# A two-layer graph kernel: sums over 128 lanes in layer one, turned one-hots by comparison in layer two

## What was changed

Layer one works with the nodes on the partitions. The one-hot has 128 columns, one per lane (node number modulo 128); one matrix product per tile, one-hot stationary, gives 128 lanes by 192 sums (weights and weighted rows) where two products of 96 by 64 did before. VectorE adds lanes 0 to 63 and 64 to 127 separately, each half into the slot of 128 nodes that its nodes belong to. The messages are then node-major: `x` is added on VectorE (it is now loaded node by node into `x1`, 384 bytes at a time, in place of a transposed copy), the sum is transposed on TensorE, copied by ScalarE and multiplied by the weights, and `x` is added again before the statistics. The product with the weights plus identity goes. The node stages run up to two groups later.

In layer two the transposed one-hot comes from a comparison on VectorE: the targets of four groups are loaded as rows, repeated over 64 partitions for each half, and compared with the node number that each partition stands for. The transposes on TensorE and the copies on ScalarE go. Edge features are loaded for two groups at once, four such buffers in place of four for one group. The data-dependent slow path is adapted and is not taken with these inputs.

```diff
             for b in range(XP):
-                sp.dma_start(xt[:, b * XN:(b + 1) * XN], x_t[:, b * XN:(b + 1) * XN]).then_inc(s_x[b], 16)
+                sp.dma_start(x1[:, b * XN:(b + 1) * XN, :], x[b * XN * P:(b + 1) * XN * P, :].rearrange(
+                    "(k p) c -> p k c", p=P)).then_inc(s_x[b], 16)
...
-                def load_edges(g):
-                    r, n = g % RE, tiles_of_group(g)
-                    if g >= RE:
-                        sp.wait_ge(s_ee, g - RE + 1)
-                    sp.dma_start(ea[0:D, r, 0:n, :], edge_t[g].rearrange("c (k e) -> c k e", e=P)[:, 0:n, :]
-                                 ).then_inc(s_ea[r], 16)
+                def load_edges(h):
+                    r = h % ES
+                    if h >= ES:
+                        sp.wait_ge(s_ee, EP * (h - ES + 1))
+                    sp.dma_start(ea[0:D, r, :, :, :], edge_t[EP * h:EP * (h + 1)].rearrange(
+                        "g c (k e) -> c g k e", e=P)).then_inc(s_ea[r], 16)
+
+                def load_targets(h):
+                    b = h % 2
+                    if h >= 2:
+                        sp.wait_ge(s_oht, TP * (h - 1))
+                    for half in range(2):
+                        sp.dma_start(dst_row[half * WIN:(half + 1) * WIN, b, :, :].rearrange("p a c -> p (a c)"),
+                                     dst_rows[h, half:half + 1, :].to_broadcast([WIN, TP * 2 * P])
+                                     ).then_inc(s_dr[b], 16)
 
                 def load_queries(g, node):
                     r = g % RE
...
-            def nodes_out(c):
+
+            def turn_merged(c):
                 pe.wait_ge(s_msg, c + 1)
                 if c:
-                    pe.wait_ge(s_norm, c)
+                    pe.wait_ge(s_mt, c)
                 for u in range(tiles_of_chunk(c)):
-                    k = c * CT + u
-                    nc.tensor.matmul(ps_y[:, u, :], mt[:, u * P:(u + 1) * P], w0_sb[:, :], start=True, stop=False)
-                    last = nc.tensor.matmul(ps_y[:, u, :], xt[:, k * P:(k + 1) * P], wi_sb[:, :],
-                                            start=False, stop=True)
+                    last = nc.tensor.transpose(ps_mt[:, u * P:(u + 1) * P], merged[:, u, :], ident[:, :])
+                last.then_inc(s_mtr, 1)
+
+            def nodes_out(c):
+                pe.wait_ge(s_mt, c + 1)
+                if c:
+                    pe.wait_ge(s_yx, c)
+                for u in range(tiles_of_chunk(c)):
+                    last = nc.tensor.matmul(ps_y[:, u, :], mt[:, u * P:(u + 1) * P], w0_sb[:, :], start=True, stop=True)
...
                 def sum_rows(g):
-                    b, r = g % 2, g % RO
+                    b, r, n = g % 2, g % RO, tiles_of_group(g)
                     pe.wait_ge(s_oh, g + 1)
-                    pe.wait_ge(s_exp, g + 1)
+                    pe.wait_ge(s_p, g + 1)
                     if g >= 2:
                         pe.wait_ge(s_add, g - 1)
-                    n = tiles_of_group(g)
-                    for j in range(2):
-                        if j:
-                            pe.wait_ge(s_p, g + 1)
-                        for u in range(n):
-                            last = nc.tensor.matmul(ps_sum0[b][:, j, :], ex[:, b, u, j * D:(j + 1) * D],
-                                                    onehot[:, r, u, :], start=u == 0, stop=u == n - 1)
+                    for u in range(n):
+                        last = nc.tensor.matmul(ps_sum0[b], onehot[:, r, u, :], ex[:, b, u, :],
+                                                start=u == 0, stop=u == n - 1)
                     last.then_inc(s_sum, 1)
...
-                def turn_onehot(g):
-                    pe.wait_ge(s_oh1, g + 1)
-                    if g:
-                        pe.wait_ge(s_oht, g)
-                    for j in range(2):
-                        last = nc.tensor.transpose(
-                            ps_t[:, j * P:(j + 1) * P],
-                            onehot[:, g % RO, 2 * j:2 * j + 2, :].rearrange("p a b -> p (a b)"), ident[:, :])
-                    last.then_inc(s_tr1, 1)
-
                 def sum_values(g):
                     b, n = g % 2, tiles_of_group(g)
+                    pe.wait_ge(s_oh1, g + 1)
                     pe.wait_ge(s_vals, g + 1)
                     if g >= 2:
                         pe.wait_ge(s_add1, g - 1)
                     for u in range(n):
-                        last = nc.tensor.matmul(ps_sum1[b], vals[:, b, u, :], onehot[:, g % RO, u, :],
+                        last = nc.tensor.matmul(ps_sum1[b], vals[:, b, u, :], onehot1[:, g % RO, u, :],
                                                 start=u == 0, stop=u == n - 1)
                     last.then_inc(s_sum1, 1)
 
-                turn_onehot(0)
                 edge_products(0)
                 query_rows(0)
-                turn_onehot(1)
...
+            def copy_merged(c):
+                n = tiles_of_chunk(c) * P
+                act.wait_ge(s_mtr, c + 1)
+                if c:
+                    act.wait_ge(s_y, c)
+                nc.scalar.copy(mt[0:D, 0:n], ps_mt[:, 0:n]).then_inc(s_mt, 1)
...
-                def copy_onehot(g):
-                    act.wait_ge(s_tr1, g + 1)
-                    if g >= 2:
-                        act.wait_ge(s_qe, g - 1)
-                    nc.scalar.copy(onehot_t[:, g % 2, :, :].rearrange("p a b -> p (a b)"), ps_t).then_inc(s_oht, 1)
...
 
-            def make_onehot(g, s):
+            def make_onehot0(g):
                 n = tiles_of_group(g)
-                V.tensor_tensor(onehot[:, g % RO, 0:n, :], iota_w[:, :].unsqueeze(1).to_broadcast([P, n, WIN]),
-                                rel[:, g, 0:n].unsqueeze(2).to_broadcast([P, n, WIN]), ALU.is_equal).then_inc(s, 1)
+                V.tensor_tensor(onehot[:, g % RO, 0:n, :], iota_w[:, :].unsqueeze(1).to_broadcast([P, n, P]),
+                                lane[:, g, 0:n].unsqueeze(2).to_broadcast([P, n, P]), ALU.is_equal).then_inc(s_oh, 1)
+
+            def make_onehot1(g):
+                n = tiles_of_group(g)
+                V.tensor_tensor(onehot1[:, g % RO, 0:n, :], iota_w[:, 0:WIN].unsqueeze(1).to_broadcast([P, n, WIN]),
+                                rel[:, g, 0:n].unsqueeze(2).to_broadcast([P, n, WIN]), ALU.is_equal).then_inc(s_oh1, 1)
...
             def messages(c):
-                o, n = ring(c), tiles_of_chunk(c) * P
+                n = tiles_of_chunk(c)
+                total, weighted = slots(c, n)[:, :, 0:D], slots(c, n)[:, :, D:W0]
+                to = merged[:, 0:n, :]
                 if c:
-                    dve.wait_ge(s_y, c)
-                V.tensor_scalar(mt[0:D, 0:n], sums0[:, 0, o:o + n], TINY, None, ALU.max).then_inc(s_ma, 1)
-                dve.wait_ge(s_ma, 2 * c + 1)
-                V.reciprocal(mt[0:D, 0:n], mt[0:D, 0:n]).then_inc(s_ma, 1)
-                dve.wait_ge(s_ma, 2 * c + 2)
-                V.tensor_tensor(mt[0:D, 0:n], mt[0:D, 0:n], sums0[:, 1, o:o + n], ALU.mult).then_inc(s_msg, 1)
-                dve.wait_ge(s_msg, c + 1)
-                V.memset(sums0[:, :, o:o + n], 0.0).then_inc(s_zero, 1)
+                    dve.wait_ge(s_mtr, c)
+                V.tensor_scalar(to, total, TINY, None, ALU.max).then_inc(s_ma, 1)
+                dve.wait_ge(s_ma, 3 * c + 1)
+                V.reciprocal(to, to).then_inc(s_ma, 1)
+                dve.wait_ge(s_ma, 3 * c + 2)
+                V.tensor_tensor(to, to, weighted, ALU.mult).then_inc(s_ma, 1)
+                dve.wait_ge(s_ma, 3 * c + 3)
+                V.tensor_tensor(to, to, x1[:, c * CT:c * CT + n, :], ALU.add).then_inc(s_msg, 1)
+                V.memset(slots(c, n), 0.0).then_inc(s_zero, 1)
 
...
             def node_stats(c):
                 n = tiles_of_chunk(c)
                 dve.wait_ge(s_y, c + 1)
+                if c:
+                    dve.wait_ge(s_norm, c)
+                V.tensor_tensor(ys[:, 0:n, :], ps_y[:, 0:n, :], x1[:, c * CT:c * CT + n, :], ALU.add).then_inc(s_yx, 1)
+                dve.wait_ge(s_yx, c + 1)
                 for u in range(n):
-                    last = V.bn_stats(bn[:, u, :], ps_y[:, u, :])
...
-                def add_rows(g, at):
+                def add_rows(g, low, high):
                     dve.wait_ge(s_sum, g + 1)
                     if g:
                         dve.wait_ge(s_add, g)
                     else:
                         dve.wait_ge(s_zero, 1)
-                    acc = sums0[:, :, bass.ds(at, WIN)]
-                    V.tensor_tensor(acc, acc, ps_sum0[g % 2], ALU.add).then_inc(s_add, 1)
-
-                def fold_ring(c):
-                    dve.wait_ge(s_add, last_group(c) + 1)
-                    link(V.tensor_tensor(sums0[:, :, 0:WIN], sums0[:, :, 0:WIN], sums0[:, :, RN:SW], ALU.add))
-                    link(V.memset(sums0[:, :, RN:SW], 0.0))
+                    acc = sums0[0:WIN, bass.ds(low, W0)]
```

(128 more changed lines are left out.)

67 lines of the change are left out of this document (34 added, 33 removed).

## What the kernel has to compute

```python
# layer one, per edge (src, dst)
m = relu(x[src]) + 1e-7
ex = exp(m - segment_max(m, dst)[dst])
msg = segment_sum(ex / segment_sum(ex, dst)[dst] * m, dst)
x = layernorm(x + (x + msg) @ W + b)
# layer two
Q, K, V = x @ Wq + bq, x @ Wk + bk, x @ Wv + bv      # as 8 heads of 12
E = edge_attr @ We + be
score = exp(clip(sum_over_head(K[src] * Q[dst] / sqrt(12) * E), -5, 5))
h = segment_sum(V[src] * score, dst) / (segment_sum(score, dst) + 1e-6)
x = layernorm(x + h)
```

## Where the time went without the edit

| what | value |
|---|---|
| median of three runs | 4345.17 us (4343.29 to 4346.44) |
| the profiled execution | 4342.29 us, span 4340.5 us |
| busy in the span: GpSimd / PE / VectorE / ScalarE | 75% / 69% / 42% / 19% |
| chain that ended last | GpSimd 74%, issue 23%, all else 3% |
| GpSimd waiting on issue | 1010.7 us in 3317 places, 0.3 us at most |
| GpSimd waiting for the tables between the layers | 35.1 us, once |
| first layer's first VectorE work on rows | at 45.87 us |
| second layer's first gather | at 2217.80 us |
| DMA, mean busy share of 16 engines: layer one / layer two | 0.20 / 0.47 |

### Its profile

One profiled execution on the slowest core, in us unless ns is written; L12 is line 12 of the kernel. 1 busy time (PEld: TensorE's weight loads), 2 busy tenths in 40 slices (PEclk: granted clock), 3 DMA queues, 4 the chain that ended last, 5 costly groups with the idle time before them and its releaser, 6 DMA issues.

```text
span 4340.5 us, 52541 instructions
## 1 busy us (share of the span) xinstructions
PE 3003.1 (69%) x16572; PEld 2760.8 (64%) x16572; DVE 1837.9 (42%) x5136; ACT 821.4 (19%) x1933; POOL 3273.1 (75%) x3330
## 2 busy tenths in 40 slices
PE   4666656666666656666668777777777877777886
PEld 4555555555555555555557777777766776667776
DVE  4232223322233222322245555555555555555555
ACT  1222222222222222222211111111111111111111
POOL 7777777777777777777757777777777777777776
PEclk9999999999999999998556777767777667777667
DMA  4221221122212211122134444444444444444443
GB/s 108 44 43 44 49 44 43 44 45 47 44 43 44 49 43 44 44 43 49 43 85 128 130 128 128 130 130 128 128 133 129 128 129 132 128 131 128 130 130 104
DMA packets 277580, 376.85 MB, mean 87 GB/s; under 512 B 140757, under 2 KB 183414, under 8 KB 277302
## 3 DMA queue, kind: packets, MB, share of 16 engines
q0 software_dynamic: 132864, 245.03, 23.1%
q1 hardware_dynamic: 144438, 128.41, 10.4%
HBM read 353.82 MB, written 19.32 MB: 86 GB/s over the span
## 4 chain that ended last, share of the span: by engine, by line
POOL 74%; issue 23%; DMA 1%; SPq 1%; DVE 1%; PE 0%; ACT 0%; POOLq 0%; ACTq 0%; DVEq 0%
POOL rows L405 74%; SPq L284 0%; DMA we_sb<-in_we 0%; DMA rows<-key_value,src_i 0%; PE banks L467 0%; DVE mt L767 0%; SPq L282 0%; PE banks L448 0%; DMA rows<-in_x,src_i 0%; PE banks L449 0%; DMA key_value<-qkv 0%; DVE vals L894 0%; DVE prod L888 0%; PE banks L554 0%; PE banks L493 0%
## 5 line engine op out<-in xcount | busy, mean ns | idle before, releaser
L405 POOL DMA_INDIRECT rows<-in_x,src_i x1661 | 1673.2, 1007 | 507.4 <-issue 505.6
L405 POOL DMA_INDIRECT rows<-key_value,src_i x1661 | 1598.5, 962 | 540.8 <-issue 505.1
L493 PE MATMUL banks<-onehot,ex 128*96 128x64 f32 x6644 | 1158.3, 368 | 787.5 <-issue 765.1
L493 PEld LDWEIGHTS banks<-onehot,ex 128*96 128x96 f32 x6644 | 1098.6, 277 | 861.7 <-issue 835.0
L838 DVE SCALAR_TENSOR_TENSOR ex<-relu,ex 128x384 f32<-128x384 f32 x416 | 230.9, 555 | 1470.5 <-ACT ex L633 1470.5
L888 DVE TENSOR_TENSOR prod<-rows,banks 128x384 f32<-128x384 f32 x416 | 230.2, 553 | 965.8 <-DMA rows<-key_value,src_i 965.7
L523 PE MATMUL banks<-we_sb,ea 97*128 97x96 f32 x3322 | 625.6, 350 | 0.0
L523 PEld LDWEIGHTS banks<-we_sb,ea 97*128 97x128 f32 x3322 | 575.5, 260 | 0.0
L543 PE MATMUL banks<-ident,onehot 128*128 128x128 f32 x832 | 242.1, 386 | 465.8 <-DVE onehot L742 464.5
L554 PEld LDWEIGHTS banks<-onehot,vals 128*104 128x104 f32 x3322 | 520.1, 244 | 3.3 <-DVE vals L894 3.3
L554 PE MATMUL banks<-onehot,vals 128*104 128x64 f32 x3322 | 517.7, 321 | 2.9 <-DVE vals L894 2.9
(11 more groups left out here) (90 smaller groups left out, 1285.5 us busy)
## 6 DMA issues: line engine op xcount, KB each, us to landing
ea<-in_edge_t SPq DMA_DIRECT2D x415, 192.0 KB
rows<-in_x,src_i POOLq DMA_INDIRECT x1661, 2.5
rows<-key_value,src_i POOLq DMA_INDIRECT x1661
qw<-query SPq DMA_DIRECT2D x832, 24.0 KB
key_value<-qkv SPq DMA_DIRECT2D x24, 384.0 KB, 3.4
xt<-in_x_t SPq DMA_DIRECT2D x7, 672.0 KB, 18.1
query<-qkv SPq DMA_DIRECT2D x24, 192.0 KB, 2.1
out<-outs SPq DMA_DIRECT2D x24, 192.0 KB
```

Source lines behind the costliest of these rows:

```text
L405: pool.indirect_dma_start(out=to[0:n, r, u, :], out_offset=None, in_=table, in_offset=bass.IndirectOffsetOnAxis(ap=src_i[0:n, g * G + u:g ...
L493: last = nc.tensor.matmul(ps_sum0[b][:, j, :], ex[:, b, u, j * D:(j + 1) * D], onehot[:, r, u, :], start=u == 0, stop=u == n - 1)
```

## On the chip

Change in run time: +0.59%.

The changed kernel takes 4370.88 us (median of 8 runs, 4364.41 to 4375.77) against 4344.25 us before (8 runs): ratio 1.0059, 95% interval 1.0048 to 1.0070. It is 26.6 us slower; 95 us slower was forecast (4440 us; the sum in the prediction comes to 4448 us, and nothing in it says where the 8 us went).

The account below looks back on a forecast made before the run. GpSimd, issuing 1661 indirect gathers per layer one after another, was taken to bound the kernel. 4345 + 95 (layer two's gathers) + 8 (start-up and between the layers) = 4448 us; predicted 4440 us, range 4360 to 4510.

Parts of the forecast that it names:

- The mechanism: Both layers: a gather starting while VectorE runs an operation with both inputs in SBUF goes on only when that ends.
- The step that failed: the size: Layer two: the one-hot, behind the turned compare, covers a gather's start; 416 x 0.28 = 116 us, net +95 us.
- every group is hit by nearly the whole operation: Layer two: the one-hot holds one gather once per group, about 0.28 us each, 416 times.
- VectorE keeps starting at a fixed delay after a group's last gather: VectorE starts each group at a fixed delay after its last gather, so the pattern of held gathers repeats.
- The targets' traffic: Layer two: the targets' 128 KB per group also make landings less even; no size given.
- Layer one was given 0: Layer one: the weighing keeps its place and the wider one-hot ends before the next gather starts: 0.
- The two small terms: Start-up, with x in rows of 384 bytes: +5 us; longer chain between the layers (transposes, copy, two adds): +3 us.

## Afterwards

### Why the prediction was wrong, and where it was right

**The main cause.** The kernel is bound by 3322 gathers that GpSimd issues one after another, 0.945 us each and 0.30 us between them. What lengthens them is VectorE: a gather whose point, some 0.12 us after its start, falls in an operation with both tensor inputs in SBUF takes longer by what is left of it. The change added a compare, 0.35 us per group, in layer two, ahead of the one-hot. It pushes the one-hot, which has both inputs in SBUF, onto more points, and holds gathers itself. With that instruction and the waits on it left out the changed kernel took 4348.0 us in place of 4370.9: 22.9 of the 26.6 us; with all of layer two put back it took 4348.1. The trace shows the same place: the gathers of layer two were busy 32.8 us longer, out of 34.0 us between the two profiled executions.

**The mechanism was right in the main.** The prediction rested on the rule that a gather which starts during a VectorE operation with both inputs in SBUF goes on only when that operation ends. Moving one input of layer one's weighing into PSUM in the kernel before, and nothing else of VectorE's work, gave 4252.1 against 4344.0 us, where about 4250 had been expected. The Trainium skill, "SBUF — State Buffer", section "Who interferes with whom", has the rule: a VectorE instruction with two SBUF inputs contends with a GpSimd instruction that reads SBUF, and one with at most one SBUF input outside the two-port modes does not. The trace agrees: before, some 300 gathers had their point in the middle of the second product, which reads one input from PSUM, with 0.30 us left of it, and took less than 0.01 us longer. The rule as the prediction had it is not complete, though. The new compare has one tensor input and held gathers too, which the prediction did not count.

**The step that failed: the size.** The prediction said that the one-hot, pushed back by the compare, would hold one gather in every group by 0.28 us, 416 x 0.28 = 116 us and net 95. The gathers of layer two took 32.8 us longer in all. Two assumptions were wrong.

- That every group is hit by nearly the whole operation. The prediction read from one group that the one-hot just misses a gather; in fact it held 154 gathers in the kernel before (17 us). Even without the targets' loads, when the rows' arrivals are as regular as before, the timeline has 268 gathers held by the one-hot, 0.18 us each (49 us), not 416 by 0.28. The compare pushed the one-hot back by 0.26 us, not 0.3, and a gather whose point falls where the compare ends gets through before the one-hot takes over. In that kernel the gathers of layer two took 38.6 us longer than before.
- That VectorE keeps starting at a fixed delay after a group's last gather. The median delay (first product of the group less start of its last gather, from the timelines) rose from 2.79 to 3.90 us and the 90th percentile from 3.75 to 6.04. The targets' loads do this, not the compare: with the targets loaded once the two figures were 2.85 and 3.63, with the compare left out and the loads kept 3.75 and 5.91, with neither 2.74 and 3.40. So in the changed kernel the operations fall all over the gathers: 140 gathers were held by the one-hot (24 us together; counted where a gather took over 0.02 us longer), 138 by the weighing of values (26 us) and 158 by the compare itself (11 us; the runs don't show which of its properties holds a gather). Before it was 154 by the one-hot (17 us) and 68 by the weighing (10 us); with the compare left out and the loads kept, 128 (16 us) and 90 (20 us).

These hits are not independent of each other. Every gather that the weighing of values held was followed by a held one: behind 68 of 68 in the kernel before the one-hot held the next (0.14 us left), behind 138 of 138 in the changed kernel the compare (0.07 us left). So most gathers that the compare held are such followers.

**The targets' traffic was put on the wrong side.** The prediction counted it as a further cost, without a price. It is one only without the compare: 4348.0 us with the loads against 4336.4 without, intervals just apart. With the compare the kernel that loads the targets is no slower than the one that does not (4370.9 and 4381.9 us, intervals that overlap a little). The two costs don't add. That traffic moves the operations off as well as onto the gathers' starts fits the timelines and was not tested by itself.

**Layer one and the seams.** Layer one was given 0; with layer two put back the kernel took 4348.1 us, +4.1 us, an interval that holds zero. Its gathers took 4.2 us longer in the trace. Inside that the weighing's hold fell from 95 to 88 us, and gathers that met the clearing of a chunk's sums rose from 5 to 23, from 5 to 12 us together. The two small terms had the wrong sign: the first weighing of rows began at 42.8 us in place of 45.9, though `x` came in rows of 384 bytes (+5 us had been given), and the wait between the layers was 32.5 us in place of 35.1 (+3 given). Two reciprocals lie in that wait; on 128 partitions they took 2.55 and 1.35 us, on 96 before 3.35 and 1.75, which is 1.2 us less. What else pays for the added transposes was not tested. The start-up was hardly on the path either way: the gathers run eight groups ahead of it, and waited once for a free buffer, 1.0 us before and 0.3 us after.

**What stays open.** The gathers of an untouched layer two took 28.9 us more than 1661 x 0.945 in the kernel before and 37.5 us more when only layer one's rows were moved to PSUM; so single figures of this kind are good to some 9 us, and the split of the 22.9 us into the compare's own hold and the shift of what follows is read from one trace of each kernel.

### What to carry to other kernels

Where GpSimd issues gathers back to back and sets the end, list VectorE's operations by where their inputs lie: those with two SBUF inputs, and here the turned compare with one, are paid in part on GpSimd's path even though VectorE is half idle. One input of layer one's weighing in PSUM made it free, which was worth 92 us here. Work that leaves TensorE and ScalarE for VectorE is then not free even if the engines it leaves are busier. Price such a cost as the number of hits times the mean remainder rather than as one full hit per period, and follow a held gather to the next one, since a hit fixes where the following gathers start (138 of 138 were followed by another here). Keep the chain that ended last apart from the cause: the changed kernel without the compare and the targets' loads had 45% of that chain on PE, at half clock, and took 4336.4 us, no longer than the kernel before.

### What the runs showed of the hardware

- The hold is short. A gather of 0.94 us was lengthened by what ran some 0.12 us after its start (its point). VectorE operations with two SBUF inputs that began later within the gather neither lengthened it nor were lengthened (the weighing of values at 2991.03 us, inside the gather of 2990.38 us before, took its 0.55 us). Nor did one hold a gather in its own first 0.09 us: of the 391 gathers with their point in layer one's weighing before, 19 had it there and took no longer.
- With the turned compare it goes both ways. In the changed kernel 51 of the 416 compares took 0.37 to 0.57 us in place of 0.35 (6.6 us of VectorE's time in all). They began 0.49 to 0.69 us after the start of a gather, and all ended 1.06 us after it. On one column none did.
- At the change from the compare to the one-hot a waiting gather gets in: 157 of the 158 that the compare held in the changed kernel went on at its end, although the one-hot's start stands 0.08 us earlier in the trace. With the targets loaded once, the gather of 3009.15 us took 0.95 us although the one-hot started at 3009.20 us behind a compare that ended at 3009.28 us.
- It does not get in everywhere. A gather with its point in the clearing of layer one's sums, a MEMSET with no input at all, went on only at the end of the weighing behind it, 5 times of 5 before (1.03 us longer each) and 23 of 23 after (0.51 us). The clearing of layer two's sums held none (5 gathers before). Why, the runs don't show. The first of the five:

```profile
493.65 0.91 DVE L771 MEMSET sums<- 96x1024 f32 x1 [0.28 <-DVE mt L769]
493.81 1.98 POOL L405 DMA_INDIRECT rows<-in_x,src_i  x1 [0.30 <-issue]
494.48 0.49 DVE L838 SCALAR_TENSOR_TENSOR ex<-relu,ex 128x384 f32<-128x384 f32 x1
```

- A compare of 128x1 with a per-partition operand took 0.20 us, one of 128x256 0.35 us, so shrinking an operation does not take it away.
- With the transposes gone TensorE's granted clock was 0.52 (near the 1.2 GHz level) from 2300 to 4250 us, in layer two, while it was busy for 87% of the time (1690 of 1950 us); before it was 0.72 at 78%. From 500 to 2000 us, in layer one, with half as many products, it was 0.66 at 54% against 1.00 at 62%. These are one execution each: over the executions of the kernel before the mean granted clock ran from 0.61 to 0.86, with times within 0.4% of each other.
